# Other steps for the second values, the queries and the keys of the coming batch, and a new order of the first batch

**Trace summary.** How to read it: one execution, slowest core, us unless ns; L and a number is a source line. 1 busy time by engine, 2 the same in 40 slices (tenths; PEclk the granted TensorE clock), 3 DMA queues, 4 the chain that set the end, 5 groups by cost and what they waited for, 6 DMA issues and landing times. The chain is left out here.

```text
span 915.8 us, 28668 instructions
## 1 busy us (share of the span) xinstructions
PE 866.5 (95%) x12040; PEld 305.6 (33%) x12047; DVE 316.4 (35%) x919; ACT 570.8 (62%) x645; POOL 92.7 (10%) x147
## 2 busy tenths in 40 slices
PE   7999999999999999999999999999999999989874
PEld 2322222333333423334323433334323332324443
DVE  2222216331452216331363324532263314421631
ACT  3466777666577666766676666676676667776110
POOL 3100101110000101011101101001011100010011
PEclk9999999999999999999999999999999999999998
DMA  5060201120001200111001200202001100100000
GB/s 179 2 236 1 76 3 25 48 77 8 2 25 48 77 7 25 48 31 48 8 24 48 77 8 2 68 5 78 7 2 47 31 8 1 48 1 5 5 25 9
DMA packets 24955, 33.73 MB, mean 37 GB/s; under 512 B 1231, under 2 KB 22009, under 8 KB 24825
## 3 DMA queue, kind: packets, MB, share of 16 engines
q1 hardware_dynamic: 23672, 30.81, 10.4%
q0 software_dynamic: 1152, 1.05, 1.0%
HBM read 26.61 MB, written 5.24 MB: 35 GB/s over the span
## 5 line engine op out<-in xcount | busy, mean ns | idle before, releaser
L469 ACT ACTIVATE probs<-pair_bank 128x1024 f32<-128x1024 f32 x512 | 496.3, 1021 | 241.2 <-ACTq L468 241.2
L439 PE MATMUL pair_bank<-q_sb,k_sb 32*64 32x512 f32 x4096 | 286.2, 612 | 17.1 <-PEq L436 17.0
L458 PE MATMUL o_bank<-probs,va 128*32 128x512 f32 x2048 | 272.8, 604 | 3.3 <-PEq L455 2.2
L439 PEld LDWEIGHTS pair_bank<-q_sb,k_sb 32*64 32x64 f32 x4096 | 61.3, 129 | 147.2 <-issue 147.1
L458 PEld LDWEIGHTS o_bank<-probs,va 128*32 128x32 f32 x2048 | 41.3, 108 | 207.0 <-issue 122.3
L256 PE MATMUL m_bank<-wv_sb,ctx_in 128*32 128x256 f32 x1024 | 61.3, 379 | 0.4 <-PEq L271 0.4
L256 PE MATMUL m_bank<-ctx_in,wk_sb 128*32 128x512 f32 x480 | 58.1, 592 | 0.0
L542 DVE STREAM_TRANSPOSE o_blk<-o_bank 128x512 f32<-128x512 f32 x32 | 22.9, 717 | 93.8 <-DVEq L541 93.8
L595 DVE TENSOR_SCALAR q_sb<-m_bank,parity 128x512 f32<-128x512 f32 x30 | 21.1, 746 | 81.0 <-DVEq L593 81.0
L256 PEld LDWEIGHTS m_bank<-wv_sb,ctx_in 128*32 128x32 f32 x1024 | 33.9, 110 | 35.8 <-issue 20.4
L583 DVE TENSOR_SCALAR va<-m_bank,valid 128x256 f32<-128x256 f32 x64 | 28.0, 478 | 49.9 <-DVEq L577 49.9
(11 more groups left out here) (164 smaller groups left out, 595.6 us busy)
## 6 DMA issues: line engine op xcount, KB each, us to landing
ctx_in<-in_ctxT SPq DMA_DIRECT2D x8, 1024.0 KB, 5.0
x_in<-in_x SPq DMA_DIRECT2D x8, 512.0 KB, 4.0
x<-in_x SPq DMA_DIRECT2D x8, 512.0 KB, 4.3
mask_in<-in_mask SPq DMA_DIRECT2D x8, 512.0 KB, 3.9
out_dram<-base SPq DMA_DIRECT2D x8, 512.0 KB, 5.2
mask_row<-in_mask SPq DMA_DIRECT2D x8, 128.0 KB, 3.9
wqkv<-in_wqkvT SPq DMA_DIRECT2D x1, 768.0 KB
w<-in_w1T SPq DMA_DIRECT2D x1, 682.0 KB
```

The source lines that it names most:

```text
L439: last = nc.tensor.matmul(pair_bank[pairs[r // 2]][j:j + 64, r % 2], key_tile(b, s, r)[:, j:j + 64], query_tile(b, s, r), start=True, stop ...
L458: last = nc.tensor.matmul(o_bank[32 * r:32 * r + 32], va[b % 2][:, t, HV * h:HV * h + 32], probs[s % 2][:, r], start=(t == 0), stop=(t == ...
L469: nc.scalar.activation(probs[s % 2][:, 2 * e:2 * e + 2, :], pair_bank[p][:], ACT.Exp, scale=HD ** -0.5).then_inc(s_free[p], 1)
```

**Old kernel.**

| what | value |
|---|---|
| time, median of 3 runs (lowest, highest) | 920.99 us (918.51, 922.82) |
| profiled execution, its own time | 918.08 us |
| profiled execution, its span | 915.8 us |
| TensorE matmul busy (PE) | 866.5 us, 95% of the span |
| ScalarE busy (ACT) | 570.8 us, 62% |
| VectorE busy (DVE) | 316.4 us, 35% |
| GpSimd busy (POOL) | 92.7 us, 10% |
| PE busy from 440 to 560 us | 118.41 of 120 us |
| granted TensorE clock, mean | 0.995 |
| scores of step 17 in two neighbouring batches, start | 391.15 and 496.37 us, 105.22 us apart |

**Computes.**

```python
# x (8, 512, 256), ctx (8, 1024, 256), mask (8, 512, 1024), all float32 but the mask; 16 heads of 16
def attn(q, kv, mask):
    query, key_, value = heads(q @ w_q.T), heads(kv @ w_k.T), heads(kv @ w_v.T)
    scores = where(mask, -1e9, einsum("bhqd,bhkd->bhqk", query, key_) / 4)
    return unheads(softmax(scores) @ value) @ w_o.T
x = x + attn(layernorm(x), ctx, mask)
def ffn(x):                                   # on the 128 rows of each batch with the highest x @ w_router
    sel = take(x, top_k(x @ w_router, 128))
    x_attn = causal_self_attention(rmsnorm(sel) * g1, W_qkv) @ W_out.T
    h2 = rmsnorm(sel + x_attn) * g2
    return x.at[rows].set(sel + x_attn + silu(h2 @ W1.T) * (h2 @ W2.T) @ W3.T)
return x + ffn(layernorm(x))
```

**Patch.** In the middle batches the values block `V1` goes from step 12 to step 16, behind `fs`; `Q0` goes in one piece to step 12; `Q1` in two halves to steps 17 and 18; `K01` in two halves to steps 0 and 1; and `K00`, of the batch after the next one (kind "X"), in two halves to steps 30 and 31. In batch 0 the context comes in two loads of 512 keys, the second half of `K01` follows `Q0`, the valid keys are transposed in the prologue, the ones columns of `va` are written ahead of the wait for `V0`, the spare products behind `Q0` are 2 and not 10, and the scores wait for fewer banks. Each `Q` block now releases its even heads ahead of its odd ones, and the scores wait for keys in halves.

```diff
--- before.py
+++ after.py
@@ -42,7 +42,7 @@
 
 MISC = 7
 
-BANK_FIRST = {"xT0": 0, "xT1": 1, "K00": 2, "Q0": 3, "K01": 4, "valid": MISC}
+BANK_FIRST = {"xT0": 0, "xT1": 1, "K00": 2, "K01": 4, "Q0": 5, "valid": MISC}
 BANK_LAST = {"wo0": 0, "wo1": 1, "spread": 7, "gather": 0, "hidT": 7, "kq": 0, "v": 1, "pv": 7, "wout": 0,
              "hid2T": 1, "flag": 6, "u0": 7, "w0": 0, "u1": 1, "w1": 2, "down": 3}
 
@@ -50,29 +50,29 @@
 
 
 FS_STEP = 16
-PE_SLOT = [("P", "K00", 0, False), ("P", "K01", 1, False), ("F", "wo0", 2, False), ("F", "wo1", 3, False),
+PE_SLOT = [("P", "K01:0", 0, False), ("P", "K01:1", 1, False), ("F", "wo0", 2, False), ("F", "wo1", 3, False),
            ("P", "V0", 4, True), ("P", "K10", 5, False), ("F", "spread", 6, False), ("P", "K11:0", 7, False), ("P", "K11:1", 8, False),
-           ("P", "xT0", 9, False), ("P", "xT1", 10, False), ("F", "gather", 11, False), ("P", "V1", 12, False),
+           ("P", "xT0", 9, False), ("P", "xT1", 10, False), ("F", "gather", 11, False), ("P", "Q0", 12, False),
            ("F", "hidT", 13, False), ("F", "kq", 14, False), ("F", "v", 15, False),
-           ("F", "fs", FS_STEP, False), ("P", "Q0:0", 17, False), ("P", "Q0:1", 18, False), ("F", "pv", 19, False),
-           ("P", "V2", 20, False), ("F", "wout", 21, False), ("P", "V3", 22, False), ("F", "hid2T", 23, False),
+           ("F", "fs", FS_STEP, False), ("P", "V1", FS_STEP, False), ("P", "Q1:0", 17, False), ("P", "Q1:1", 18, False),
+           ("F", "pv", 19, False), ("P", "V2", 20, False), ("F", "wout", 21, False), ("P", "V3", 22, False), ("F", "hid2T", 23, False),
            ("F", "u0", 24, False), ("F", "w0", 25, False), ("F", "u1", 26, False), ("F", "w1", 27, False),
-           ("F", "down:0", 28, False), ("F", "down:1", 29, False), ("P", "Q1:0", 30, False), ("P", "Q1:1", 31, False)]
-ACT_SLOT = [("P", "K00", 0), ("P", "K01", 1), ("P", "K10", 5), ("F", "spread", 6), ("P", "K11", 8), ("P", "xT0", 9),
+           ("F", "down:0", 28, False), ("F", "down:1", 29, False), ("X", "K00:0", 30, False), ("X", "K00:1", 31, False)]
+ACT_SLOT = [("P", "K01", 1), ("P", "K10", 5), ("F", "spread", 6), ("P", "K11", 8), ("P", "xT0", 9),
             ("P", "xT1", 10), ("F", "hidT", 13), ("F", "v", 15), ("F", "fs", FS_STEP), ("P", "differ", 21),
-            ("F", "hid2T", 23), ("F", "u0", 24), ("F", "u1", 26)]
+            ("F", "hid2T", 23), ("F", "u0", 24), ("F", "u1", 26), ("X", "K00", 31)]
 DVE_ORDER = [("A", "norm3"), ("F", "wo0"), ("F", "wo1"), ("P", "V0"), ("F", "y"), ("P", "stats"), ("P", "xn"), ("F", "rank0"),
-             ("N", "norm0"), ("F", "rank1"), ("F", "rank2"), ("F", "rank3"), ("F", "gather"), ("P", "V1"), ("F", "base"),
-             ("F", "kq"), ("N", "norm1"), ("P", "Q0"), ("F", "pv"), ("P", "V2"), ("F", "wout"), ("P", "V3"),
-             ("N", "norm2"), ("F", "u0"), ("F", "w0"), ("F", "u1"), ("F", "w1"), ("F", "down"), ("P", "Q1")]
-
-PE_SLOT_0 = [("I", "valid", 0, False), ("I", "V0", 0, False), ("I", "V1", 1, False), ("I", "K10", 2, False),
+             ("N", "norm0"), ("F", "rank1"), ("F", "rank2"), ("F", "rank3"), ("F", "gather"), ("P", "Q0"), ("F", "base"),
+             ("F", "kq"), ("N", "norm1"), ("P", "V1"), ("P", "Q1"), ("F", "pv"), ("P", "V2"), ("F", "wout"), ("P", "V3"),
+             ("N", "norm2"), ("F", "u0"), ("F", "w0"), ("F", "u1"), ("F", "w1"), ("F", "down")]
+
+PE_SLOT_0 = [("I", "V0", 0, False), ("I", "V1", 1, False), ("I", "K10", 2, False),
              ("I", "V2", 3, False), ("I", "K11", 4, False), ("I", "V3", 5, False), ("I", "Q1", 6, False), ("P", "K00", 8, False), ("P", "K01", 9, False),
              ("P", "K10", 10, False), ("P", "K11", 11, False), ("P", "V0", 12, False), ("P", "V1", 13, False),
              ("P", "xT0", 15, False), ("P", "xT1", 17, False), ("P", "V2", 18, False), ("P", "Q0", 19, False),
-             ("P", "V3", 21, False), ("P", "Q1", 23, False)]
+             ("P", "V3", 21, False), ("P", "Q1", 23, False), ("X", "K00:0", 30, False), ("X", "K00:1", 31, False)]
 ACT_SLOT_0 = [("I", "K10", 2), ("I", "K11", 4), ("P", "K00", 8), ("P", "K01", 9), ("P", "K10", 10), ("P", "K11", 11),
-              ("P", "xT0", 15), ("P", "xT1", 17), ("P", "differ", 20)]
+              ("P", "xT0", 15), ("P", "xT1", 17), ("P", "differ", 20), ("X", "K00", 31)]
 DVE_ORDER_0 = [("I", "V0"), ("I", "V1"), ("I", "V2"), ("I", "V3"), ("I", "Q1"), ("P", "stats"), ("N", "norm0"), ("P", "xn"), ("P", "V0"),
                ("P", "V1"), ("N", "norm1"), ("P", "V2"), ("P", "Q0"), ("P", "V3"), ("P", "Q1"), ("N", "norm2")]
 POOL_ORDER = [("F", "var"), ("P", "var"), ("F", "rms0"), ("F", "causal"), ("F", "rms1"), ("P", "differ"), ("F", "add")]
@@ -87,7 +87,7 @@
 
 SPARE = {"wo0": 12, "spread": 24, "gather": 36, "hidT": 10, "pv": 14, "wout": 6, "hid2T": 10}
 SPARE_FIRST = 18
-SPARE_Q0 = 10
+SPARE_Q0 = 2
 
 PE_FFN_MAX = ["wo0", "wo1", "spread", "gather", "hidT", "kq", "v", "sc0", "sc1", "sc2", "sc3", "pT0", "pT1", "pT2", "pT3",
               "pv", "wout", "hid2T", "u0", "w0", "u1", "w1", "down"]
...
@@ -276,7 +276,7 @@
 
             if stage[0] == "K":
                 m, half = int(stage[1]), int(stage[2])
-                if stage == "K00":
+                if stage == "K00" and part != 1:
                     pe.wait_ge(ctx_ready, 16)
                     pe.sem_inc(ctx_ready, -16)
                 dst = bank[i] if part == 1 else take_bank(pe, i)
@@ -425,9 +425,10 @@
         def pe_scores(pe, b, s):
 
 
-            if s % (STEPS // M2) == 0:
-                pe.wait_ge(k_sb_ready, 2)
-                pe.sem_inc(k_sb_ready, -2)
+            if s % (KT // 2) == 0 and s // KT % 2 == 0:
+                pe.wait_ge(k_sb_ready, 1)
+                pe.sem_inc(k_sb_ready, -1)
+            if s % KT == 0:
                 pe.wait_ge(q_sb_ready, 1)
                 pe.sem_inc(q_sb_ready, -1)
             pairs = [ring(b, s, e) for e in range(2)]
@@ -573,11 +574,12 @@
                 dve.drain().then_inc(x_free, 1)
             elif stage[0] == "V":
                 n = int(stage[1])
+                if n == 0:
+
+                    for t in range(KT):
+                        nc.vector.tensor_copy(by_head(va[b % 2][:, t])[:, :, HD], ok[:, t:t + 1].broadcast_to([P, H]))
                 dve.wait_ge(done["V"], 1)
                 dve.sem_inc(done["V"], -1)
-                if n == 0:
-                    for t in range(KT):
-                        nc.vector.tensor_copy(by_head(va[b % 2][:, t])[:, :, HD], ok[:, t:t + 1].broadcast_to([P, H]))
                 for e in range(2):
                     t = 2 * n + e
                     last = nc.vector.tensor_scalar(by_head(va[b % 2][:, t])[:, :, 0:HD],
@@ -591,9 +593,8 @@
                 m = int(stage[1])
                 dve.wait_ge(done["Q"], 1)
                 dve.sem_inc(done["Q"], -1)
-                for par in range(2):
-                    last = nc.vector.tensor_scalar(q_sb[b % 2][:, m, par], bank[i], parity[:, par:par + 1], None, ALU.mult)
-                last.then_inc(bank_free[i], 1)
+                nc.vector.tensor_scalar(q_sb[b % 2][:, m, 0], bank[i], parity[:, 0:1], None, ALU.mult).then_inc(q_sb_ready, 1)
+                nc.vector.tensor_scalar(q_sb[b % 2][:, m, 1], bank[i], parity[:, 1:2], None, ALU.mult).then_inc(bank_free[i], 1)
                 dve.drain().then_inc(q_sb_ready, 1)
 
         def square_sum(dve, src, col):
@@ -792,7 +793,7 @@
 
         def slots(b, table):
 
-            has = {"A": b > 0, "F": b > 0, "N": True, "P": b < B - 1, "I": True}
+            has = {"A": b > 0, "F": b > 0, "N": True, "P": b < B - 1, "X": b < B - 2, "I": True}
             return [e[1:] + (e[0],) for e in table if has[e[0]]]
 
 
@@ -816,7 +817,12 @@
                 load_x(sp, 0)
                 for w, n, s in ((w_perm_in[0], "wkT", "wk"), (w_perm_in[1], "wqT", "wq")):
                     sp.dma_start(w, io[n].rearrange("(c p) n -> p c n", p=P)).then_inc(w_in[s], 16)
-                load_ctx(sp, 0)
+                sp.wait_ge(ctx_free, 1)
+                sp.sem_inc(ctx_free, -1)
+                for e, ready in enumerate((ctx_ready, w_in["ctx_half"])):
+                    keys = slice(e * 512, (e + 1) * 512)
+                    sp.dma_start(ctx_in[:, :, keys], io["ctxT"][0].rearrange("(c p) k -> p c k", p=P)[:, :, keys]
+                                 ).then_inc(ready, 16)
                 sp.dma_start(wv[:], io["wvT"].rearrange("(c p) n -> p c n", p=P)).then_inc(w_in["wv"], 16)
                 for b in range(B):
                     sp.dma_start(rows_u8[b * KT:(b + 1) * KT], io["mask"][b, 0].rearrange("(t p) -> t p", p=P)
@@ -916,8 +922,8 @@
                     for s in range(STEPS):
                         act_scores(act, b, s)
                         for stage, at, kind in todo:
-                            if at == s and kind in ("P", "I"):
-                                act_project(act, stage, b + (kind == "P" and stage != "differ"), MISC)
+                            if at == s and kind in ("P", "I", "X"):
```

(31 more changed lines are left out.)

**Forecast.** The prediction took TensorE to bound the middle, busy 118.41 of 120 us. From 920.99 us it took 7.2 us for six middle batches and about 4.5 us for the start, giving 909.3 us, range 904.5 to 915.0 us.

**Outcome.** Faster: a run takes 1.4% less time than it did.

| what | before | after |
|---|---|---|
| time, median of 4 runs (lowest, highest) | 920.16 us (918.51, 922.82) | 907.30 us (905.59, 908.78) |
| ratio, 95% interval | | 0.9858 (0.983 to 0.9885) |
| profiled execution, its own time | 918.08 us | 908.64 us |
| profiled execution, its span | 915.8 us | 906.5 us |
| PE busy from 440 to 560 us | 118.41 us | 119.70 us |

What follows compares the result with a forecast made beforehand.

Steps and rivals of the forecast that it cites:

- `V1` fills the wait: Middle, step 16: 1.91 us of matmuls fill the 1.28 us wait behind the FFN's scores, about 1.2 us a batch, 7.2 in all.
- The moves of queries and keys leave TensorE's work as it was: Middle batches: as many blocks are halved as before but one, put at 0.1 us a batch.
- `K00` in batch 0 and none in batch 6 cancel: Batches 0 and 6: the third batch's `K00` moves into batch 0, batch 6 has none; taken to cancel, no net time.
- The first scores at 18.0 us: Start: earlier half context, half of `K01` behind `Q0` and even heads first bring scores from 19.86 to 18.0 us, 1.8 us.
- The first scores began behind both halves of `Q0`'s copy: Start, kernel before: first scores begin at 19.86 us, after both halves of the copy, 1.41 us from 17.69 us.
- Ones columns and valid keys off the path: Start: ones columns, 2.06 us on VectorE during TensorE's 2.15 us wait, cost nothing if written before; valid keys' transpose saves 0.5 us.
- The strongest way to a slower kernel: Six middle batches: a second ScalarE or VectorE wait costs 1.3 us beyond savings, 8 us in all: 924.5 us; slower, chance 0.03.
- `Q0`, which holds `m_bank` longer than `V1` did: Middle, ahead of `hidT`: `Q0` holds the bank 0.5 us longer, which could give back part of the middle's gain.

**Why the prediction was right, and what of it missed.**

The change made the kernel 12.9 us faster (920.16 to 907.30 us; ratio 0.9858, 0.983 to 0.9885). The main cause is that TensorE, busy 98.7% of the middle, no longer stands 1.28 us in each of six batches behind the FFN's scores, waiting for a pair of PSUM banks that ScalarE was reading; `V1`'s 1.93 us of matmuls, which need no pair, run there. The second cause is the start, where the first values product begins 3.96 us earlier; 3.62 us of this is shown to be the change's. The prediction said 909.3 us in a range of 904.5 to 915.0 us.

- *`V1` fills the wait, which with one more halved block a batch at 0.1 us gives 1.2 us a batch, 7.2 us in all.* The size and the wait were right. A batch went from 105.22 to 104.00 us, 1.22 us. With `V1` put behind the FFN's scores in the old kernel and nothing else changed, a batch took 104.37 us and the kernel 915.82 us against 921.10 us. With everything changed but `V1` ahead of the FFN's scores in the same step, the wait came back (1.29 us) and a batch took 104.86 us. So `V1`'s place alone is worth 0.85 us a batch, 5.1 us in all.
- *The moves of queries and keys leave TensorE's work as it was.* They did more than the prediction said: the other 0.37 us of a batch is theirs. With `V1` moved alone, steps 0, 1 and 12 take 3.75, 3.76 and 2.41 us from scores to scores, the last with a wait of 0.30 us for ScalarE. In the changed kernel they take 2.90, 2.90 and 3.76 us, for `K01` is halved over two steps and `Q0` stands in step 12. All the other steps agree to 0.01 us. So `V1` moved alone leaves a hole, and halving one block more, which the prediction counted as a cost, is part of what fills it. Which of the two moves brings how much, no run shows.
- *`K00` in batch 0 and none in batch 6 cancel.* Nearly. Between the first values and the FFN's scores of batch 1 the kernel gained 0.92 us (3.96 to 4.88), and from those of batch 6 to those of batch 7 another 0.54 us. Together that is 1.46 us, the 1.22 us of a sixth batch and some 0.2 us more. The five batches between gained 6.39 us, five times 1.22 us and 0.3 us from single steps that were longer in one of the two executions (one wait of the old kernel was 1.56 us).
- *The first scores at 18.0 us, 1.8 us earlier, by half of the context sooner, half of `K01` behind `Q0` and the even heads released first.* The size was off: 18.52 us, 1.34 us earlier. Two loads have no gain that the runs show: the keys' first matmul, which waits for the context, began at 10.99 and 11.52 us in two executions with one load, and at 10.63, 10.65, 11.04 and 11.46 us in four with two. So 0.34 of the 1.34 us (10.99 to 10.65) is within what executions differ by. The other 1.00 us is the change's: from the keys' first matmul to the first scores it was 8.87 and 8.91 us in those two and is 7.87 or 7.88 us in those four. Nearly all of it, 0.93 us, lies behind `Q0`'s first matmul (4.25 us before, 3.32 us after).
- *The first scores began behind both halves of `Q0`'s copy.* This reading was incomplete. The copy ended at 19.10 us, but TensorE ran spare products until 19.77 us, and the scores followed at 19.86 us. Now two spare products end at 18.52 us, where the scores begin, again with no idle time. The fewer spare products (2.11 us of them before, 0.61 us now) and the release of the even heads (their copy ends at 18.04 us, that of the odd ones at 18.70 us) are both needed for 18.52 us. No run separates them.
- *Ones columns and valid keys off the path, 2.15 and 0.5 us.* Right: from the first scores to those of step 2 it was 9.58 us and is 6.96 us, 2.62 us less. `V0`'s matmuls begin 1.05 us behind the first scores and not 1.73 us, which is 0.68 us for the valid keys, and TensorE's wait for the first values went from 2.15 to 0.21 us, 1.94 us for the ones columns. The 1.00 and the 2.62 us make the 3.62 us of the start that are shown to be the change's. With the copies alone put behind the wait for `V0` again, TensorE waited 2.77 us and not 0.21 us for the first values.
- *The strongest way to a slower kernel: each batch gains a second wait in place of the first.* It did not come: between 200 and 700 us the changed kernel has no wait of TensorE but the 0.30 us ahead of the FFN's scores. `Q0`, which holds `m_bank` longer than `V1` did, held up nothing.

Up to the spread of the last FFN the two traces differ by 11.76 us; the prediction's sum was 11.7 us. That the two agree so closely is luck in part: the start gave 3.96 us where 4.5 us was forecast, and from there to the FFN's scores of batch 7 it was 7.85 us where 7.2 us was forecast. The median gained 12.86 us, 1.1 us more than the traces differ by there. The runs of one kernel lie 1.6 to 6.7 us apart, those of the changed kernel from 905.59 us at a mean granted clock of 0.997 to 908.78 us at 0.994, so that remainder is not shown to be of the change. One way in which it could be: in one of three profiled executions with a wait of over 2 us for the first values, the clock fell right behind the wait and cost 1.66 us (last section); the changed kernel no longer has this wait. No run tests it.

The GpSimd side of the start can be read with the Trainium skill as well. The eight copies of ones took 2.06, 2.11 and 2.67 us where GpSimd streamed beside them, and 0.72 us in the middle, where GpSimd was idle (69.88 us) or ran an instruction of 128x4 (140.85 us). The Trainium skill, in "SBUF — State Buffer", section "Who interferes with whom", says that VectorE and GpSimd share one pair of SBUF ports, that it is an exclusive lock, and that a copy can take it when it runs in one of its two-port modes. The traces agree in direction; which mode these copies ran in they do not show, and no run here took GpSimd's work away to isolate it.

**What to carry to other kernels.**

Where an in-order engine waits for another to give back a buffer, look for work of that engine which needs no such buffer and put it directly behind the instructions that took the last one: one place earlier in the same step filled the short wait of 0.30 us and left the long one of 1.28 us. What is taken from another step leaves a hole there, and if the step without it is bound by the other engine, fill the hole too: here another block put into it and one block halved over two steps brought 0.37 of the 1.22 us a batch. In a prologue, write what needs no result ahead of the wait for it.

**What the runs showed of the hardware.**

TensorE's clock can differ between executions at the same place. Behind the idle time ahead of the last FFN's spread, 2.02 us in both kernels, the clock was granted in full before and at the lower level, 0.50 or 1.2 GHz, after. By stretches (window, length, busy time of PE, PEld, DVE, ACT and POOL, granted clock, DMA share, GB/s), before and then after:

```profile
864.00:866.00 2.00, 2.00 (x11) 0.91 (x10) 1.50 (x8) 0.60 (x1) 0.00 (x0) 1.00 0.00 0
866.00:868.00 2.00, 2.00 (x11) 0.88 (x9) 1.93 (x8) 0.00 (x0) 0.00 (x0) 1.00 0.00 0
```

```profile
852.00:854.00 2.00, 2.00 (x9) 0.80 (x7) 1.57 (x7) 0.60 (x1) 0.00 (x0) 0.66 0.00 0
854.00:856.00 2.00, 2.00 (x7) 0.66 (x5) 1.85 (x8) 0.00 (x0) 0.00 (x0) 0.50 0.00 0
```

It cost 1.69 us: the 36 spare products there (35 in the record of the kernel before) took 9.62 us and not 7.93 us, and from the spread to the transposes of `hid` it was 15.11 us and not 13.42 us. The kernels with `V1` ahead of the FFN's scores and with the start's changes alone show 15.11 us too, the ones with `V1` moved alone and with the ones columns put back 13.43 us or less, so it goes with no part of the change that the runs separate.

The same was seen at the start. In the kernel with `V1` moved alone, whose start is the old one, the clock fell behind the 2.13 us for which TensorE waited for the first values:

```profile
27.26 1.84 PE L458 MATMUL o_bank<-probs,va 128*32 128x512 f32 x8 [2.13 <-PEq L455]
```

The stretch behind it, in the columns of the two above:

```profile
28.00:30.00 2.00, 2.00 (x20) 1.03 (x16) 0.00 (x0) 0.00 (x0) 0.00 (x0) 0.50 0.00 0
```

From the scores of step 1 to those of step 2 it was 7.65 us there and 5.99 us in the kernel before, 1.66 us more. Behind the waits of 2.15 and 2.77 us at the same place in two other executions the clock stayed in full. A gain of a few microseconds is better read from equal work in the two traces ahead of such a place than from the ends of the spans.

Two loads of 512 KB, issued one behind the other, brought no half clearly sooner than one load of 1,024 KB brought the whole. From its issue to its landing the first half took 6.7 to 7.5 us in four executions, the second 7.6 to 8.4 us, and the whole 7.0 and 7.6 us in two.
